# Flamingo block with a mixture of experts, fp32, one core: new instruction orders, the second expert's gathers placed behind all additions to out, and the gathered transposes ahead of the last shared down tile

## What was changed

The lists of TensorE, ScalarE and VectorE are reordered for the four batches and the choice of tokens, with new bank tables. Seven bfloat16 matmuls on a zeroed tile are issued first on TensorE. The load of the shared weights moves behind the contexts and rows of x. Both halves of `slot_products` stand together, and `token_rows` follows `hot_slots(1)` directly. The first expert's gathered transposes are issued ahead of `down(3, 3)`, whose addition moves behind the first `gathered_lower` steps. The fifth accumulating store, `add_to_out(2, 0)`, is issued before the gathers. ScalarE makes the second expert's `w2` parts only once all shared down tiles are finished. The number of matmuls, apart from the seven, is the same.

```diff
--- before.py
+++ after.py
 NIBBLE = 16
 CAND = NIBBLE - 1
 ROUNDS = 2 * LEVELS
+WARM = 7
 EARLY = 10
 W1N, W2N = KD, 2
 NV = 2
...
@@ -238,15 +240,15 @@
         total_ps = bank[7][:, 0:2 * E * NT]
         prefix_ps = bank[7][:, 2 * E * NT:4 * E * NT]
         spare_ps = bank[7][:, 0:2 * E]
-        slots_ps = bank[6][:, 0:NV * GE * E]
-
-        FRONT = ((4, 6, 5, 7, 4, 6, 5, 4), (7, 5, 6, 7, 6, 4, 7, 4), (5, 5, 7, 6, 4, 7, 6, 4), (5, 5, 6, 4, 5, 5, 7, 7))
+        slots_ps = bank[1][:, 0:NV * GE * E]
+
+        FRONT = ((4, 6, 5, 7, 4, 5, 6, 7), (5, 4, 6, 7, 4, 6, 7, 4), (5, 5, 6, 7, 4, 6, 7, 4), (5, 5, 4, 6, 7, 4, 6, 7))
         CTX, X0, KEYS, X1, X2, KVC, X3, ATTEND = range(8)
         X_AT = (X0, X1, X2, X3)
-        ROWS_BANK = ((6, 7, 4, 5), (4, 5, 6, 7), (5, 7, 6, 5), (0, 1, 2, 3))
-        UP_BANK = (((7, 4), (6, 4)), ((4, 5), (7, 4)), ((4, 0), (1, 5)), ((0, 2), (0, 1)))
-        DOWN_BANK = ((5, 6, 2, 3), (4, 1, 6, 3), (4, 5, 2, 3), (4, 5, 0, 1))
-        GATE_BANK = (6, 6, 6, 7)
+        ROWS_BANK = ((5, 7, 5, 6), (6, 4, 5, 6), (7, 5, 6, 4), (0, 1, 2, 3))
+        UP_BANK = (((5, 7), (7, 4)), ((5, 6), (7, 5)), ((5, 6), (0, 3)), ((4, 2), (5, 0)))
+        DOWN_BANK = ((4, 1, 2, 5), (6, 0, 1, 3), (4, 6, 2, 3), (4, 5, 6, 7))
+        GATE_BANK = (4, 4, 6, 7)
...
@@ -334,16 +336,16 @@
             sp.wait_ge(ld_wk, 16)
             load_ctx(1)
             load_x(1)
-            load_x(2)
-            load_raw(0, sw1[0], sw2[0])
             sp.wait_ge(p_ctxT, 1)
             load_ctx(2)
+            load_x(2)
             load_x(3)
+            sp.wait_ge(p_ctxT, 2)
+            load_ctx(3)
+            load_raw(0, sw1[0], sw2[0])
             sp.wait_ge(c_start, 2)
             sp.dma_start(h_dram[0:1, :].rearrange("o (p f) -> (o p) f", p=PAD),
                          wrow[0:PAD, :, :].rearrange("p t n -> p (t n)")[:, 0:HW // PAD]).then_inc(st_pad, 16)
-            sp.wait_ge(p_ctxT, 2)
-            load_ctx(3)
             store_rows(0)
             store_rows(1)
             store_rows(2)
...
@@ -468,10 +470,13 @@
                 if c == 1:
                     last.then_inc(r_slot, 1)
 
+            pe.wait_ge(c_warm, 1)
+            for _ in range(WARM):
+                nc.tensor.matmul(bank[0][:, :], junk[:, 0, 0:P], junk[:, 0, :], start=True, stop=True)
             pe.wait_ge(c_pool, 2)
-            context(0)
             pe.wait_ge(ld_wk, 16)
             transpose(bank[7][:, 0:C], Wk_rows[:, :]).then_inc(c_wk, 1)
+            context(0)
             pe.wait_ge(c_wkT, 1)
             keys(0)
             pe.wait_ge(ld_x[0], 16)
@@ -480,157 +485,159 @@
             pe.wait_ge(e_ctxT, 1)
             x_cols(0, 2)
             pe.wait_ge(e_kvT, 1)
+            keys_back(0)
+            pe.wait_ge(e_xT, 1)
             x_cols(0, 3)
-            pe.wait_ge(e_xT, 1)
-            keys_back(0)
             pe.wait_ge(e_xT, 2)
-            context(1)
+            attend(0)
             pe.wait_ge(e_xT, 3)
-            attend(0)
-            pe.wait_ge(e_xT, 4)
             pe.wait_ge(ld_x[1], 16)
             x_cols(1, 0)
             scores(0)
             pe.wait_ge(e_kvc, 1)
+            context(1)
+            pe.wait_ge(e_xT, 4)
             keys(1)
+            pe.wait_ge(e_outT, 1)
+            x_cols(1, 1)
+            pe.wait_ge(e_xT, 5)
+            x_cols(1, 2)
             pe.wait_ge(e_ctxT, 2)
-            x_cols(1, 1)
-            pe.wait_ge(e_outT, 1)
-            keys_back(1)
-            pe.wait_ge(e_xT, 5)
             context(2)
             pe.wait_ge(e_kvT, 2)
-            x_cols(1, 2)
+            keys_back(1)
             pe.wait_ge(e_xT, 6)
             x_cols(1, 3)
-            pe.wait_ge(e_kvc, 2)
+            pe.wait_ge(e_xT, 7)
             attend(1)
             pe.wait_ge(e_ctxT, 3)
             pe.wait_ge(ld_x[2], 16)
             x_cols(2, 0)
-            pe.wait_ge(e_xT, 7)
-            x_cols(2, 1)
             pe.wait_ge(e_scaled, 4)
             scores(1)
+            pe.wait_ge(e_kvc, 2)
+            keys(2)
             pe.wait_ge(e_xT, 8)
-            keys(2)
+            x_cols(2, 1)
             pe.wait_ge(e_outT, 2)
             x_cols(2, 2)
             pe.wait_ge(e_xT, 9)
             context(3)
+            pe.wait_ge(e_kvT, 3)
+            keys_back(2)
             pe.wait_ge(e_xT, 10)
             x_cols(2, 3)
...
+            pe.wait_ge(e_hT, 11)
+            gate(2)
             pe.wait_ge(e_scaled, 13)
             rows_back(3, 0)
             pe.wait_ge(e_scaled, 14)
             rows_back(3, 1)
-            pe.wait_ge(e_hT, 11)
-            gate(2)
             pe.wait_ge(e_scaled, 15)
             rows_back(3, 2)
+            logits(2)
             pe.wait_ge(e_scaled, 16)
             rows_back(3, 3)
-            logits(2)
             pe.wait_ge(e_u, 4)
             gate(3)
             logits(3)
-            pe.wait_ge(e_g, 4)
             pe.wait_ge(e_hT, 12)
-            up(2, 0, 0)
             pe.wait_ge(w2_lo, 2)
             down(0, 0)
-            pe.wait_ge(e_hT, 13)
+            pe.wait_ge(e_g, 4)
+            up(2, 0, 0)
+            pe.wait_ge(e_z, 3)
             up(2, 0, 1)
             pe.wait_ge(c_start, 3)
             pe.wait_ge(e_z, 4)
             count(0)
-            pe.wait_ge(e_hT, 14)
+            pe.wait_ge(e_hT, 13)
             up(2, 1, 0)
             count(1)
+            pe.wait_ge(e_hT, 14)
             down(0, 1)
             pe.wait_ge(e_hT, 15)
             down(0, 2)
             count(2)
             pe.wait_ge(e_hT, 16)
-            down(0, 3)
-            pe.wait_ge(e_u, 5)
-            down(1, 0)
+            up(2, 1, 1)
             count(3)
             pe.wait_ge(e_y, 1)
-            up(2, 1, 1)
+            up(3, 0, 0)
             count(4)
+            pe.wait_ge(e_u, 5)
+            down(0, 3)
...
@@ -640,33 +647,31 @@
             pe.wait_ge(e_y, 3)
             up(3, 0, 1)
             count(7)
-            pe.wait_ge(e_y, 4)
+            pe.wait_ge(e_g, 6)
             down(1, 3)
-            pe.wait_ge(e_y, 5)
+            pe.wait_ge(e_u, 7)
             down(2, 0)
             pe.wait_ge(c_start, 4)
             total_and_prefix()
-            pe.wait_ge(e_g, 6)
+            pe.wait_ge(e_y, 4)
+            up(3, 1, 0)
+            pe.wait_ge(e_y, 5)
             down(2, 1)
-            pe.wait_ge(e_u, 7)
-            up(3, 1, 0)
             pe.wait_ge(e_y, 6)
             up(3, 1, 1)
             pe.wait_ge(e_y, 7)
             slot_products(0)
+            slot_products(1)
             pe.wait_ge(e_g, 7)
             down(2, 2)
-            slot_products(1)
             pe.wait_ge(e_y, 8)
             down(2, 3)
             pe.wait_ge(e_y, 9)
             down(3, 0)
+            pe.wait_ge(e_u, 8)
+            down(3, 1)
             pe.wait_ge(e_y, 10)
-            down(3, 1)
-            pe.wait_ge(e_u, 8)
             down(3, 2)
-            pe.wait_ge(e_g, 8)
-            down(3, 3)
...
@@ -693,6 +698,9 @@
 
             def routed_up(e, half, part):
                 piece = 2 * part + half
+                if e == 0:
+                    at = TT * (NB - 1) + piece + 1
+                    pe.wait_ge(e_y if at <= EARLY else e_ya, at if at <= EARLY else at - EARLY)
                 if e > 0:
                     if e == 1 and piece == 2:
                         pe.wait_ge(r_spareR, 1)
@@ -740,9 +748,13 @@
                 if half == 1:
                     last.then_inc(q_y, 1)
 
-            pe.wait_ge(e_y, EARLY)
-            pe.wait_ge(e_ya, TT * NB - EARLY)
+            pe.wait_ge(e_g, 8)
+            pe.wait_ge(r_idx, 1)
+            pe.wait_ge(e_ya, 1)
+            pe.wait_ge(e_ya, 2)
             gathered_first()
+            down(3, 3)
+
             for e in range(E):
                 pe.wait_ge(w1_lo, W1N * (e + 2))
...
             act.wait_ge(ld_bk, 16)
             keys_copy(0)
+            act.wait_ge(ld_gates, 32)
+            nc.scalar.activation(gt[:, :], gates[:, :], ACT.Tanh).then_inc(c_tanh, 1)
             x_copy(0, 0)
             x_copy(0, 1)
+            keys_back_copy(0)
             x_copy(0, 2)
-            keys_back_copy(0)
             x_copy(0, 3)
             out_copy(0)
             x_copy(1, 0)
+            squares(0, (0, 1))
             context_copy(1)
-            squares(0, (0, 1, 2))
-            upper_shared_w1((0,))
-            squares(0, (3,))
+            squares(0, (2, 3))
             keys_copy(1)
             x_copy(1, 1)
+            x_copy(1, 2)
             keys_back_copy(1)
-            x_copy(1, 2)
-            act.wait_ge(ld_gates, 32)
-            nc.scalar.activation(gt[:, :], gates[:, :], ACT.Tanh).then_inc(c_tanh, 1)
+            x_copy(1, 3)
+            upper_shared_w1((0,))
...
-            gate_upper(1, 1)
+            told_rows()
+            gate_tanh(2, 0)
             act.wait_ge(st_h, 16 * NB)
             upper_expert_w1(0, (0,))
             shared_rows(0, 0)
-            gate_tanh(2, 0)
+            shared_rows(0, 1)
```

(216 more changed lines are left out.)

84 lines of the change are left out of this document (22 added, 62 removed).

## The program it belongs to

```python
x = x + tanh(g_xattn) * attn(layernorm(x), ctx)      # x: (4, 512, 512), ctx: (4, 512, 128)
    # kv = ctx @ W_k.T + b_k ; out = x_norm @ kv ; sim = out @ kv.T * 512**-0.5
    # attn = softmax(layernorm(sim) * gamma + beta)
x = x + tanh(g_ffn) * moe(layernorm(x))              # 2048 tokens of 512
    # shared = (x1 * silu(x2)) @ shared_w2, (x1, x2) = split(h @ shared_w1), F = 256
    # gates: top 2 of 7 experts by sigmoid(h @ gate_w + bias)
    # each expert keeps its CAP = 292 best tokens: gather rows, the same FFN with its own weights,
    # scale by the gate, scatter-add into the output
```

## Baseline

| | before |
|---|---|
| median of 3 runs | 257.38 us (256.88 to 257.64) |
| profiled execution: its time / its span | 255.87 us / 254.1 us |
| TensorE (PE) busy | 225.5 us, 89% of the span |
| VectorE (DVE) busy | 183.4 us, 72% |
| ScalarE (ACT) busy | 138.7 us, 55% |
| GpSimd (POOL) busy | 82.8 us, 33% |
| granted TensorE clock, mean | 0.976 |

### One profiled run, no edit

How to read it: one execution, slowest core, us unless ns; L and a number is a source line. 1 busy time by engine, 2 the same in 40 slices (tenths; PEclk the granted TensorE clock), 3 DMA queues, 4 the chain that set the end, 5 groups by cost and what they waited for, 6 DMA issues and landing times.

```text
span 254.1 us, 3584 instructions
## 1 busy us (share of the span) xinstructions
PE 225.5 (89%) x1182; PEld 171.8 (68%) x1182; DVE 183.4 (72%) x458; ACT 138.7 (55%) x314; POOL 82.8 (33%) x88
## 2 busy tenths in 40 slices
PE   2897968999999988999999996999999999999920
PEld 1644543677568767677667775978898989888800
DVE  0477988889979898888989999858484848482300
ACT  3546985997785854221344304566666665754320
POOL 6502002012030020100211347364776766453370
PEclk9999997999999999999999999999999999999985
DMA  6799000800626033910750939998989896471651
GB/s 211 269 349 341 7 0 5 325 0 0 230 103 249 0 114 115 387 46 3 74 93 11 158 73 319 209 367 265 225 242 206 239 242 184 65 97 8 87 77 17
DMA packets 23084, 38.19 MB, mean 150 GB/s; under 512 B 4054, under 2 KB 6262, under 8 KB 23066
## 3 DMA queue, kind: packets, MB, share of 16 engines
q1 hardware_dynamic: 16570, 25.30, 28.8%
q0 software_dynamic: 5536, 11.62, 25.4%
q10 hardware_dynamic: 960, 1.05, 1.2%
HBM read 22.70 MB, written 15.26 MB: 149 GB/s over the span
## 4 chain that ended last, share of the span: by engine, by line
PE 40%; DVE 25%; ACT 10%; issue 9%; DMA 7%; DVEq 2%; POOL 2%; SPq 1%; POOLq 1%
PE bank L375 26%; DMA w_raw<-in_L_ffn_shared_w 6%; PE bank L370 4%; PE bank L712 3%; DVEq L1197 2%; ACT junk L849 2%; PE bank L408 2%; DVE hit L1356 2%; DVE prob L1231 2%; DVE prob L1225 2%; DVE xs L1242 2%; PE bank L451 1%; PE bank L426 1%; DVE h L1256 1%; POOL rs L1109 1%
## 5 line engine op out<-in xcount | busy, mean ns | idle before, releaser
L1186 POOL DMA_INDIRECT out<-yr,tok_out x21 | 33.6, 1601 | 25.3 <-ACT yr L1032 14.0
L784 ACT ACTIVATE gT_hi<-gf 128x292 fp32r<-128x292 f32 (+3 forms) x23 | 11.4, 500 | 30.7 <-DVE gf L1278 18.0
L375 PE MATMUL bank<-hT_hi,w1s_hi 128*128 128x512 f32 x64 | 26.7, 417 | 0.3 <-DVE th L1273 0.3
L375 PE MATMUL bank<-hT_hi,w1s_lo 128*128 128x512 f32 x64 | 25.0, 391 | 0.0
L375 PE MATMUL bank<-hT_lo,w1s_hi 128*128 128x512 f32 x64 | 25.0, 390 | 0.0
L1032 ACT ACTIVATE yr<-bank,wslot 128x512 f32<-128x512 f32 (+1 forms) x21 | 13.9, 688 | 12.8 <-PE bank L375 12.0
L375 PE MATMUL bank<-w2s_hi,gT_hi 128*128 128x512 f32 (+1 forms) x50 | 20.8, 415 | 0.0
L1158 POOL DMA_INDIRECT xg<-h_rows,tok x14 | 15.0, 1073 | 16.5 <-DVE wslot L1580 10.0
L375 PE MATMUL bank<-w2s_hi,gT_lo 128*128 128x512 f32 (+1 forms) x50 | 19.6, 391 | 0.0
L375 PE MATMUL bank<-w2s_lo,gT_hi 128*128 128x512 f32 (+1 forms) x50 | 19.5, 391 | 0.0
L1109 POOL TENSOR_TENSOR rs<-vs,mhalf 128x4 f32<-128x4 f32 x4 | 4.5, 1113 | 43.4 <-DVE vs L1218 43.4
(11 more groups left out here) (221 smaller groups left out, 638.9 us busy)
## 6 DMA issues: line engine op xcount, KB each, us to landing
w_raw<-in_L_ffn_routed_w SPq DMA_DIRECT2D x7, 1024.0 KB
w_raw<-in_L_ffn_routed_w SPq DMA_DIRECT2D x7, 512.0 KB
xs<-in_x SPq DMA_DIRECT2D x3, 1024.0 KB, 12.4
h_rows<-h SPq DMA_DIRECT2D x3, 1024.0 KB, 4.2
out<-xs POOLq DMA_DIRECT2D x5, 512.0 KB
out<-xs SPq DMA_DIRECT2D x2, 1024.0 KB, 7.4
out<-xs SPq DMA_DIRECT2D x4, 512.0 KB, 5.5
ctxb<-in_ctx SPq DMA_DIRECT2D x4, 256.0 KB, 7.2
```

The source lines that it names most:

```text
L375: last = nc.tensor.matmul(out_ap, w, m, start=first and n == 0, stop=final and n == len(todo) - 1)
L784: return nc.scalar.activation(dst, src, ACT.Copy)
L1186: g_.indirect_dma_start(rows, index(tok_out, e, g), yr[e % 2][0:GSZ[g], g, :], None, bounds_check=T - 1, compute_op=ALU.add).then_inc(scat ...
```

## Expected

TensorE was taken to bound the kernel where the change acts. Gains of 2.5 + 1.0 + 1.2 = 4.7 us at best, less 1.4 us for new waits, gave 257.4 - 3.3 = 254.1 us, range 250.8 to 258.4 us.

## Timing with the edit

Faster: a run takes 1.5% less time than it did.

The changed kernel takes 253.69 us (median of 4 executions, 252.97 to 253.80) against 257.51 us: a ratio of 0.985, 95% interval 0.9825 to 0.9875. The profiled execution took 253.72 us with a span of 252.0 us and a mean granted clock of 0.988, where the kernel before had 255.87 us, 254.1 us and 0.976. That profile of the kernel before was one of its quicker executions, so the two traces show 2.1 us of a difference of 3.8 us.

What follows compares the result with a forecast made beforehand.

Steps and rivals of the forecast that it cites:

- The waits of attention, 2.5 us: TensorE's waits in two keys_back steps and ahead of the third batch's attend: about half of 5.26 us won, 2.5 us.
- The clock, 1.0 us: Third batch's attend: eight matmuls slow at a clock lowered after idle stretches; 1.0 of the 1.7 us counted as won.
- The early matmuls, no gain: Start of TensorE's list: the seven warm matmuls run while the first context is loading; no gain counted.
- The down tile over ScalarE's copies, 1.2 us: First gather: the last shared down tile lies over ScalarE's copies, so TensorE's wait of 1.19 us goes; counted as 1.2.
- The wait for the gathered rows, 0.89 us: First gather: TensorE's wait for rows mostly stays, as many down tiles as before standing behind the last slot products.
- The deduction of 1.4 us for new waits: Where up(1, ...) and the gates were reordered: 1.4 us taken off the 4.7 us for new waits.
- The feared loss in the counts: Choice of tokens: VectorE's new order holds up counts, 0.5 us in each of eight rounds, 258.8 us; chance of slower 0.20.

## Review

### Why the sum came out right, and which of its steps did not hold

**The main cause.** Before the change, TensorE's granted clock fell to half, from 2.4 to 1.2 GHz, near 40 us: both profiles of that kernel show it (0.66 and 0.68 from 40 to 45 us), and the mean clock speaks for it in most executions. After the change both profiles have 1.00 there. The fall lies on the eight matmuls of the third batch's attend, which took 5.40 us instead of 3.67 us. The profile shows what TensorE did before it fell: from 35.6 to 39.6 us it idled 2.10 and 1.26 us with 0.63 us of transposes between. With nothing but twelve meaningless matmuls put into the idle stretches near 22 and 36 us, and no list changed, the kernel before went from 257.5 to 254.7 us, a ratio of 0.989 (0.985 to 0.993). With the seven early matmuls as well it went from 257.0 to 255.2 us, 0.992 (0.989 to 0.995). That is 2.8 and 1.8 us, against the 3.8 us which the change gave.

Spans split the rest. From the start of the third attend to the end of the span it was 214.5 us in both profiles of the kernel before; 213.0, 213.0 and 213.3 us in three profiles with its lists and no fall; and 212.4 us in both profiles of the changed kernel. So the fall near 40 us costs 1.2 to 1.5 us, and the changed lists bring 0.6 to 0.8 us at an equal clock. The third attend started at 39.61 and 40.24 us before and at 39.58 and 39.59 us after.

Executions of the kernel before order by clock as well: of the 40 that these comparisons use, 26 with a mean clock below 0.978 had a median of 257.5 us, 13 from 0.980 to 0.982 had 256.3 us, and the only one above had 254.4 us. The changed kernel's seven executions at 0.986 to 0.988 had 253.2 us. The two profiled executions of the kernel before took 255.9 and 256.4 us, and none of the longest ones was profiled: what makes those another 1 us or more longer goes with a lower mean clock, and where it lies is open.

The falls became rarer, they are not ruled out. With the last down tile put back and everything ahead of it as changed, seven of ten executions on another chip had a mean clock of 0.975 to 0.982, and still the median was 254.5 us against 257.0 us. One of them was profiled, and in it the clock fell behind a single idle stretch of 2.20 us. The changed kernel still idles 2.19 us at that place. Its two profiles had no fall ahead of the tail, and its other six executions had 0.986 to 0.988; why it fared better is open: it can be chance or the chip.

The Trainium skill, in "TensorE: Matmul & The Clock Gate", section "What's actually happening", says that the slow clock is the default and that activity releases it, and that the moment of the change varies from run to run. The runs agree: 3.67 or 3.70 us without a fall and 4.37 to 5.40 us with one for the same eight matmuls, and with near identical idle stretches of 2.11 and 1.25 us one execution of the kernel before with early matmuls kept its clock.

**The waits of attention, 2.5 us.** The prediction took half of the 5.26 us of three waits as won. This step failed. One keys_back wait went from 1.90 to 0.40 us, the other from 2.10 to 2.19 us, attend's from 1.26 to 0.30 us, and attend started at 39.58 us instead of 39.61 us. TensorE was not the path there. VectorE worked with hardly a stop from 28 us until it wrote the third batch's centred keys, at 37.09 us before and 37.58 us after; ScalarE's copies between that and attend were done sooner after the change, and the two cancel. Nor did the new order put anything more ahead of this keys_back: twelve transposes stand between it and the keys' matmuls in both kernels. The same idle time was worth much in another way, as the clock's condition.

**The clock, 1.0 us.** The prediction saw that attend's eight matmuls took 5.40 us against 3.67 us in the first batch, and put that down to a clock lowered by idle time. The mechanism was right, its size too small. The fall near 40 us is worth 1.2 to 1.7 us in full, and the term took 1.0 us. The two kernels with their idle stretches filled gained 2.8 and 1.8 us, more than that one fall, and the difference is not located.

**The early matmuls, no gain.** The prediction held the seven matmuls at the start to be free and useless, since they run while the first context loads. Free they were. But TensorE starts slow: without them the first two fp32 matmuls on the keys took 2.05 us, with them 1.10 us in two profiles (2.05 us in three others), and the third batch's two took 1.02 us. The granted clock reads 1.00 in those windows, so this shows only in the durations. In the changed kernel they were worth 1.6 us (254.67 to 253.05 us on one chip). One part is the start: the third attend began at 39.58 and 39.59 us with them and at 40.19 and 40.46 us without. The other is fewer falls: with them seven of eight executions had a mean clock of 0.986 to 0.988, and the eighth had its low time in the tail; without them five of eight had 0.980 to 0.982, and both that were profiled had the fall in attend. In the kernel before they gave nothing clear of noise, 0.9975 (0.994 to 1.001).

**The down tile over ScalarE's copies, 1.2 us.** This step failed in full. TensorE's wait of 1.19 us did go, and the first routed product started 3.66 us earlier. But VectorE had its whole list of additions and weight parts still to do and came to the routed expert only 2.15 us earlier. With the tile put back and all else as changed, the wait of 1.18 us returned, and VectorE's time from the token indices to its first routed step was 15.74 us both ways; from the indices to the end of the span it was 107.8 us with the tile put back and 108.0 us with it moved. The wait for the gathered rows, 0.89 us, which was expected to stay, went too and brought as little.

**The deduction of 1.4 us for new waits.** It was not needed. The choice of tokens, from its first step to the indices, took 45.3 us instead of 46.5 us in the two profiles (98.75 to 144.01, 100.66 to 147.20 us), and VectorE gave 1.04 us of it back behind the indices: 0.2 us net. The feared loss in the counts did not come. Its price, 258.8 us, didn't follow from its terms either: 0.5 us in each of eight rounds is 4.0 us on 257.4 us, so 2.6 us would have had to be won in attention, which is no small gain, and 258.8 us lies above the range that was stated, which ended at 258.4 us.

So 254.1 us, against 253.69 us, is two failed terms (3.7 us too much) made up by a clock term that was too small, a head start that was left out, 0.6 to 0.8 us of the lists behind the third attend, and a deduction that wasn't due. That the sum came so near is luck. The direction rested on one right observation, that attend's matmuls were slow for their kind.

### What to carry to other kernels

Compare the duration of the same instruction at different places before pricing waits: a row that takes 1.5 times as long as its twin, with a granted clock below 1.00 in its window, says that idle time just before it costs more than its own length. Filling a gap with throwaway matmuls into the bank that is written next is a cheap test, and here a cheap gain. When a wait on the bottleneck engine goes, look at which engine meets it next; a backlog on VectorE took all that TensorE won at the handover. And read more than one execution, since the clock's falls vary between them and one profile shows one draw. A mean clock alone doesn't tell where the low time lies: at 0.982 it was in the tail of one profile, where it cost nothing, and in attend in another.

### What the runs showed of the hardware that was not expected

- TensorE's clock fell to half behind two idle stretches of 2.1 and 1.3 us with 0.63 us of work between, in some executions and not in others, and once behind a single stretch of 2.20 us. It stayed low while TensorE was already busy again (0.50 from 41 to 43 us, with TensorE busy all the time).
- Added work made the kernel faster: twelve matmuls in idle stretches, 257.5 to 254.7 us.
- The first matmuls ran at half speed although the granted clock reads 1.00: 2.05 us, against 1.02 us for the same kind of pair later.
